# Last quad's outputs by tiles of 128 queries, another order in the first batch, and the last quads masked by TensorE

## What was changed

The last quad's weighing, eviction, turning, reciprocal, scaling, turning back, projection and addition are done for tiles of 128 queries in alternating banks, and the last batch's output is stored in four parts. The projection of the seventh batch's output moves from unit 4 of the last quad to behind the weighing, now at unit 6, in another bank, and the last two additions of expert results go behind its addition. Quads 29, 30 and 31 get their mask from TensorE. In the first batch, batch 1's first projection and its ropes move ahead of the spreading, four filler matmuls follow it, batch 2's moments and normalising move into the spreading and the first row maxima, and GpSimd sets the spreading matrices with 6 copies, no longer 18, ahead of keeping batch 0's rows.

```diff
@@ -60,7 +60,7 @@
     A_AT = [0, 1, 2, 3, 4, 5, 5, 6, 7, 8, 9]
     AHEAD = 7
-    WARM = 16
+    WARM = (16, 4)
     A_AT_FIRST = [2, 3, 3, 4, 5, 5, 6, 7, 8, 8, 9]
@@ -79,9 +79,9 @@
     SCATTERS = [(k, t) for k in range(2) for t in range(NT)]
     SCATTER_FROM, SCATTER_TO = ROUTED + 18, EXPERT_AT[0] - 12
-    MASKED_BY_PE = range(8, 15)
-
-    FFN_AT = [(2, 0), (2, 2), (2, 4), (2, 8), (3, 0), (3, 1), (3, 7), (3, 8)]
+    MASKED_BY_PE = [*range(8, 15), 29, 30, 31]
+
+    FFN_AT = [(2, 0), (2, 2), (2, 4), (2, 8), (3, 0), (3, 1), (3, 9), (3, 10)]
     ZEROED = [(0, 0, 5), (0, 1, 6), (0, 2, 6)]
     assert (C, S, TS, QUADS, HJ, B, E) == (P, 512, 4, 4, 4, 8, 8)
...
@@ -408,9 +409,13 @@
             sp.wait_ge(s["zrow_zero"], 1)
             for b in range(B):
                 body(b)
-            for b in range(B):
+            for b in range(B - 1):
                 store_out(b)
-            sp.wait_ge(s["out_stored"], 16 * B)
+            for t in range(TS):
+                sp.wait_ge(s["tile_added"], t + 1)
+                i = (B - 1) * TS + t
+                sp.dma_start(ot[:, i, :], rest[:, i, :]).then_inc(s["out_stored"], 16)
+            sp.wait_ge(s["out_stored"], 16 * (B - 1 + TS))
         @block.vector
@@ -602,10 +607,8 @@
             def finish_add(b):
                 dve.wait_ge(s["out_ready"], b + 1)
-                if is_last(b):
-                    dve.wait_ge(s["ffn_added"], B)
                 r = res[:, b * S:(b + 1) * S]
-                v.tensor_tensor(r, bank_o[:], r, ALU.add).then_inc(s["res_added"], 1)
+                v.tensor_tensor(r, (bank_misc if b == B - 2 else bank_o)[:], r, ALU.add).then_inc(s["res_added"], 1)
             def add_ffn(b):
                 dve.wait_ge(ffn_loaded[b % 4], 16 * (b // 4 + 1))
@@ -625,6 +628,26 @@
                     dve.wait_ge(s["eo_added"], 16 * TS * E)
                 v.tensor_tensor(otok[:].rearrange("p (t h d) -> p t h d", t=TS, h=HEADS)[:, :, 4 * j:4 * j + 4, :],
                                 turned[:, :, :, 0:DK], rec.broadcast_to([P, TS, 4, DK]), ALU.mult).then_inc(s["o_scaled"], 1)
+
+            def scale_tile(t):
+
+
+                turned = bank_a[t % 2][:, 0:P].rearrange("p (h r) -> p h r", h=4)
+                rec = o_rec[:, 4 * t:4 * t + 4].rearrange("p (h r) -> p h r", h=4)
+                dve.wait_ge(s["tile_turned"], t + 1)
+                if t == 0:
+                    dve.wait_ge(s["o_scaled"], QUADS - 1)
+                v.reciprocal(rec, turned[:, :, DK:DK + 1]).then_inc(s["tile_recip"], 1)
+                dve.wait_ge(s["tile_recip"], t + 1)
+                v.tensor_tensor(otok[:].rearrange("p (t h d) -> p t h d", t=TS, h=HEADS)[:, t, 12:16, :],
+                                turned[:, :, 0:DK], rec.broadcast_to([P, 4, DK]), ALU.mult).then_inc(s["tile_scaled"], 1)
+
+            def add_tile(t):
+                dve.wait_ge(s["tile_projected"], t + 1)
+                if t == 0:
+                    dve.wait_ge(s["ffn_added"], B)
+                r = res[:, (B - 1) * S + t * P:(B - 1) * S + (t + 1) * P]
+                v.tensor_tensor(r, bank_b[t % 2][:, 0:P], r, ALU.add).then_inc(s["tile_added"], 1)
             def weigh(e):
@@ -727,12 +750,14 @@
                                 add_ffn(FFN_AT.index((j, a)))
                             if j > 1 and a == 3:
                                 scale_o(j - 2)
+                            if j == 3 and a == 10:
+                                scale_o(2)
                         if b > 0:
                             if (j, a) == (1, 9):
                                 finish_recip(b - 1)
                             if (j, a) == (2, 9):
                                 finish_norm(b - 1)
-                            if (j, a) == (3, PROJECT + 2):
+                            if (j, a) == (3, 8 if last else PROJECT + 2):
                                 finish_add(b - 1)
             moments(0)
@@ -757,27 +782,31 @@
             v.tensor_copy(maskb[:], amask).then_inc(s["masks_cast"], 1)
             dve.wait_ge(s["ident_loaded"], 16)
             v.tensor_copy(identb[:], ident[:]).then_inc(s["masks_cast"], 1)
+            ropes_first(1, 0, bank_proj, bank_misc)
             for m in range(1, len(LED), 2):
                 dve.wait_ge(s["spread_ready"], m + 1)
                 rows, found = first_rows(m)
                 v.tensor_copy(rows, found).then_inc(s["placed_dve"], 1)
+                if m == 1:
+                    moments(2)
             for a in range(NA):
                 rowmax(0, 0, a)
+                if a == 3:
+                    normalise(2)
                 if a == 8:
                     keep_logits(0)
             negate(0, 0)
-            for w in range(2):
-                ropes_first(1, w, bank_proj, bank_misc)
-            moments(2)
+            ropes_first(1, 1, bank_proj, bank_misc)
             for a in range(AHEAD):
                 rowmax(0, 1, a)
-                if a == 2:
-                    normalise(2)
             for b in range(B):
                 body(b)
-            scale_o(2)
-            scale_o(3)
-            finish_add(B - 1)
+            for t in range(3):
+                scale_tile(t)
+            add_tile(0)
+            scale_tile(3)
+            for t in range(1, TS):
+                add_tile(t)
         @block.gpsimd
@@ -878,19 +907,20 @@
             p.memset(spread[:], 0.0).then_inc(s["ones_set"], 1)
             pool.wait_ge(s["sums_init"], 2)
             root(0)
-            keep_xn(0)
-            root(1)
             pool.wait_ge(s["ident_loaded"], 16)
             pool.wait_ge(s["ones_set"], 2)
             channels = ident[:].rearrange("p (d h) -> p h d", h=HEADS)[:, 0:4, :]
             for i in range(PARTS):
-                for w in range(2):
-                    rows = spread[:, w, i].rearrange("p h (i d k) -> p h i d k", i=PARTS, k=PARTS)
-                    for copy in range(PARTS):
-                        taken = rows[:, :, i, :, copy] if w == 0 else rows[:, :, copy, :, i]
-                        p.tensor_copy(taken, channels).then_inc(s["spread_set"], 1)
+                rows = spread[:, 0, i].rearrange("p h (i d k) -> p h i d k", i=PARTS, k=PARTS)[:, :, i]
+                taken = channels.rearrange("p h (d o) -> p h d o", o=1).broadcast_to([P, 4, DK, PARTS])
+                p.tensor_copy(rows, taken).then_inc(s["spread_set"], 1)
+                rows = spread[:, 1, i].rearrange("p h (i d k) -> p h i d k", i=PARTS, k=PARTS)[:, :, :, :, i]
+                taken = channels.rearrange("p h (o d) -> p h o d", o=1).broadcast_to([P, 4, PARTS, DK])
+                p.tensor_copy(rows, taken).then_inc(s["spread_set"], 1)
+            keep_xn(0)
+            root(1)
             keep_xn(1)
             root(2)
             for w in range(2):
...
@@ -1048,7 +1078,7 @@
                         if g == 0 and u < 2:
                             part(1, u, 1)
                         side(n)
-                        if u == EVICT_O:
+                        if u == (7 if last and j == 3 else EVICT_O):
                             if j > 0:
                                 evict_o(b, j - 1)
                             elif b > 0:
@@ -1084,12 +1114,24 @@
                 part(1, w, 0)
             for b in range(B):
                 body(b)
-            evict_o(B - 1, 3)
-
-            act.wait_ge(s["out_ready"], B - 1)
-            act.wait_ge(s["ot_ready"], 1)
-            a.copy(oT[:], bank_proj[:]).then_inc(s["ot_copied"], 1)
-
+            def copy_tile(t):
+                act.wait_ge(s["tile_weighed"], t + 1)
+                if t == 0:
+                    act.wait_ge(s["o_turned"], 2)
+                a.copy(osb[:, 1, t * P:(t + 1) * P], (bank_o, bank_misc)[t % 2][:, 0:P]).then_inc(s["tile_copied"], 1)
+
+            def copy_turned(t):
+                act.wait_ge(s["ot_ready"], t + 1)
+                if t == 0:
+                    act.wait_ge(s["out_ready"], B - 1)
+                a.copy(oT[:, t * P:(t + 1) * P], (bank_a[2], bank_proj)[t % 2][:, 0:P]).then_inc(s["ot_copied"], 1)
+
+            for t in range(3):
+                copy_tile(t)
+            copy_turned(0)
+            copy_tile(3)
+            for t in range(1, TS):
+                copy_turned(t)
         @block.tensor
@@ -1202,12 +1244,12 @@
                 ins.then_inc(s["o_turned"], 1)
             def project_o(b):
-                if is_last(b):
-                    pe.wait_ge(s["ot_copied"], 1)
-                else:
-                    pe.wait_ge(s["on_ready"], b + 1)
+                pe.wait_ge(s["on_ready"], b + 1)
+                if b == B - 2:
+                    pe.wait_ge(s["eh_relu"], HJ * E)
+                bank = bank_misc if b == B - 2 else bank_o
                 for i in range(TS):
-                    ins = t.matmul(bank_o[:, i * P:(i + 1) * P], oT[:, i * P:(i + 1) * P], wo[:], start=True, stop=True)
```

(118 more changed lines are left out.)

## What the kernel has to compute

```python
xn = _layernorm(x)                      # x: (8, 512, 128)
q, k, v = xn @ Wq, xn @ Wk, xn @ Wv     # 16 heads of 8 channels
q, k = _apply_rope(q), _apply_rope(k)
scores = einsum('bhqd,bhkd->bhqk', q, k) / dk ** 0.5
attn = softmax(where(causal, scores, -inf))
attention = einsum('bhqk,bhkd->bhqd', attn, v) ... @ Wo
...
logits = relu(xn @ rw1 + rb1) @ rw2 + rb2
vals, ids = top_k(logits, 2); probs = softmax(vals)
disp = rows of xn put in the slots of their experts (CAP = 512)
h = relu(einsum('enc,ech->enh', disp, ew1) + eb1[:, None, :])
eo = einsum('enh,ehc->enc', h, ew2) + eb2[:, None, :]
ffn = eo[ids, pos] * (probs * keep), summed over the two experts
return x + attention + ffn
```

## Where the time went without the edit

| what | before |
|---|---|
| median of 3 runs | 502.9 us (502.53 to 509.58) |
| the profiled execution's own time | 502.17 us |
| its span in the trace | 499.8 us |
| TensorE matmul busy | 451.6 us (90%) |
| VectorE busy | 349.3 us (70%) |
| ScalarE busy | 286.2 us (57%) |
| GpSimd busy | 255.8 us (51%) |
| chain that ended last | TensorE 66%, VectorE 13%, ScalarE 7%, issue 7% |

### Its profile

One profiled execution on the slowest core, in us unless ns is written; L12 is line 12 of the kernel. 1 busy time (PEld: TensorE's weight loads), 2 busy tenths in 40 slices (PEclk: granted clock), 3 DMA queues, 4 the chain that ended last, 5 costly groups with the idle time before them and its releaser, 6 DMA issues.

```text
span 499.8 us, 9450 instructions
## 1 busy us (share of the span) xinstructions
PE 451.6 (90%) x3311; PEld 249.6 (50%) x3311; DVE 349.3 (70%) x757; ACT 286.2 (57%) x547; POOL 255.8 (51%) x430
## 2 busy tenths in 40 slices
PE   7786899999987799999988999999799999999784
PEld 3343444554543344555554566565566465764242
DVE  6678687676588968877977787667675766667351
ACT  1423477666763457666757766558464656555441
POOL 5204364343451278777784336556454737456540
PEclk9898899999997989999999999999899999999669
DMA  8370355532222333444456258256445627243390
GB/s 222 110 146 5 117 160 149 153 102 70 70 73 78 100 94 95 127 121 138 123 154 169 72 157 213 58 143 165 106 106 153 160 67 183 75 86 62 87 258 23
DMA packets 63545, 59.35 MB, mean 119 GB/s; under 512 B 10322, under 2 KB 51974, under 8 KB 63498
## 3 DMA queue, kind: packets, MB, share of 16 engines
q1 hardware_dynamic: 55648, 54.99, 38.6%
q0 software_dynamic: 6656, 3.38, 5.4%
q10 hardware_dynamic: 1194, 0.38, 0.3%
HBM read 34.57 MB, written 26.90 MB: 123 GB/s over the span
## 4 chain that ended last, share of the span: by engine, by line
PE 66%; DVE 13%; ACT 7%; issue 7%; DMA 3%; POOL 2%; SPq 1%; POOLq 0%; DVEq 0%; ACTq 0%
PE bank L1190 14%; PE bank L1171 11%; PE bank L1151 10%; PE bank L1236 6%; PE bank L1228 5%; PE bank L1111 4%; DVE rmax L578 4%; PE bank L1156 4%; ACT probs L1032 3%; PE bank L1133 2%; PE bank L1118 2%; PE bank L1210 2%; PE bank L1358 1%; DVE dsp L449 1%; PE bank L1127 1%
## 5 line engine op out<-in xcount | busy, mean ns | idle before, releaser
L578 DVE TENSOR_REDUCE rmax<-bank 128x1 f32<-128x384 f32 (+3 forms) x352 | 213.5, 635 | 95.0 <-PE bank L1156 93.6
L1032 ACT ACTIVATE probs<-bank 128x512 f32<-128x512 f32 x320 | 185.5, 602 | 140.1 <-PE bank L1171 116.1
L856 POOL TENSOR_SCALAR_AFFINE_SELECT probs<-probs 128x256 f32<-128x256 f32 (+1 forms) x250 | 102.7, 528 | 162.0 <-ACT probs L1032 161.4
L1151 PE MATMUL bank<-K,Q 72*128 72x512 bf16 (+3 forms) x512 | 125.9, 304 | 12.1 <-DVE rmax L578 11.2
L1171 PE MATMUL bank<-Q,K 74*128 74x512 bf16 (+3 forms) x512 | 126.1, 310 | 10.6 <-ACT probs L1032 9.9
L1156 PE MATMUL bank<-maskb,identb 128*128 128x128 bf16 (+2 forms) x352 | 86.9, 247 | 0.0
L1190 PE MATMUL bank<-probs,vaug 128*32 128x512 f32 (+3 forms) x1024 | 82.4, 466 | 1.3 <-POOL probs L856 1.3
L1171 PEld LDWEIGHTS bank<-Q,K 74*128 74x128 bf16 x512 | 45.1, 100 | 74.8 <-ACT probs L1032 33.8
L826 POOL DMA_INDIRECT slot_rows<-xrow,slot x64 | 63.9, 998 | 22.5 <-issue 17.3
L1151 PEld LDWEIGHTS bank<-K,Q 72*128 72x128 bf16 x512 | 43.1, 99 | 42.0 <-DVE rmax L578 20.3
L1190 PEld LDWEIGHTS bank<-probs,vaug 128*32 128x32 f32 x1024 | 31.6, 115 | 52.1 <-issue 42.6
(11 more groups left out here) (142 smaller groups left out, 436.4 us busy)
## 6 DMA issues: line engine op xcount, KB each, us to landing
Q<-q_dram SPq DMA_DIRECT2D x31, 288.0 KB
K<-k_dram SPq DMA_DIRECT2D x93, 96.0 KB
o_dram<-osb SPq DMA_DIRECT2D x28, 256.0 KB, 4.5
q_dram<-parts SPq DMA_DIRECT2D x8, 384.0 KB
k_dram<-parts SPq DMA_DIRECT2D x24, 128.0 KB
ffn_rows<-w2s SPq DMA_DIRECT2D x9, 256.0 KB, 3.6
slot_rows<-w2s SPq DMA_DIRECT2D x8, 264.0 KB, 4.3
dsp<-slot_rows SPq DMA_DIRECT2D x8, 264.0 KB, 3.6
```

The lines of the kernel that those rows point to most:

```text
L578: v.tensor_reduce(rmax[:, j % 2, :].rearrange("p (h t) -> p h t", t=TS)[:, heads[0]:heads[-1] + 1, qt], bank_a[n % 3][:, 0:len(heads) * ke ...
L856: p.affine_select(out=tile, in_=tile, compare_op=ALU.is_ge, fill=0.0, base=0, pattern=[[0, tiles], [1, P]], channel_multiplier=-1).then_in ...
L1032: a.activation(probs[:, j % 2, u * 512:(u + 1) * 512], bank_b[u % 2][:], ACT.Exp, scale=SCALE).then_inc(s["exp_done"], 1)
L1151: t.matmul(bank[:, i * keys:(i + 1) * keys], Q[0:MROW, j, h, qt * P:(qt + 1) * P], K[0:MROW, j, h, 0:keys], start=(i == 0), stop=False, sk ...
```

## A guess before measuring

TensorE was taken to bound most of the kernel (90% busy), the change acting on its hold-ups and the tail. Terms 5.5 + 2 + 3 - 1.5 + 3.5 = 12.5 us took 502.9 to about 490.5 us, range 485.5 to 496.

## Timing with the edit

Faster: a run takes 4.1% less time than it did.

The changed kernel took 481.96 us (median of 5 runs, 481.80 to 485.16) against 502.9 us: the ratio is 0.9589, 95% interval 0.9538 to 0.964. The forecast was 490.5 us with a range of 485.5 to 496.

The account below looks back on a forecast made before the run.

Parts of the forecast that it names:

- the size of the first batch: First batch: earlier normalising and projection cut TensorE's waits, less VectorE and ScalarE losses; net 5.5 us with a little from the clock.
- the normalising of batch 2: First batch: done earlier on VectorE, where GpSimd should be idle, it removes some 3.5 us of TensorE's 3.88 us wait.
- the projection moved into an earlier wait of TensorE: First batch: batch 1's first projection moves into a TensorE wait ahead of the spreading; another 2 us gained.
- VectorE's added work: First batch: about 3 us of VectorE work between evictions, and ScalarE perhaps waiting for GpSimd's splits; 1 us lost.
- a little: First batch: a small gain from the clock, included in the net 5.5 us without a size of its own.
- The normalising: the mechanism: First batch: batch 2's normalising on VectorE took 4.28 us beside GpSimd's rope sums, against 1.18 us at kernel's start.
- The last negation: Last quads: a tiny VectorE operation takes 2.56 us beside GpSimd's masks, TensorE waits 2.06 us; without them 2 us gained.
- The rest of the last quads: Last quads: 3 us gained from less slow-clock time and the moved projection, minus 1.5 us for masks on TensorE.
- the clock and the moved projection: Last quads: less time near 1.2 GHz after the pause, and no earlier batch's projection ahead of the last scores; 3 us.
- the masks on TensorE: Last quads: TensorE pays about 0.1 us for each of 30 masked units, partly while waiting for exponentials; minus 1.5 us.
- The tail: From the last weighing to the span's end: whole-width steps overlap by tiles, some fixed cost per hop remaining; 3.5 us gained.
- a wait for GpSimd's masks of 1.25 us: Tail: this GpSimd wait of 1.25 us goes, as part of the 3.5 us gain.

## Review

### Why the prediction was right in direction and fell short in size

**The main cause.** The change removes pauses of TensorE behind slow or late VectorE work in two separate places, and with them stretches at the lower clock; at the very end it passes the last results on in tiles. With the first batch's changes alone the kernel took 1.8% less (ratio 0.9819, about 9.1 us); with the end's changes alone 1.5% less (0.985, about 7.5 us); with only the router's two banks exchanged 0.6% less (0.9943, interval 0.9887 to 0.9999). The product of the three ratios is 0.9617, within the interval of the whole change's 0.9589 (0.9538 to 0.964), so the parts add up as far as the runs can tell.

In the traces the change can be followed at VectorE's negations of each quad's row maxima (a quad is four heads of one batch, 32 in all). The changed kernel is 7.9 us ahead at the second, 7.8 at the last but one, 9.6 at the last, 13.2 at the last exponential and 16.4 at the end. The median gained 20.9 us. Of the 4.5 us that the traces do not have, 3.2 are there because the traced execution was that much slower than the median of its kernel.

**The step that failed most: the size of the first batch.** The prediction put it at 5.5 us net: 3.5 from the normalising of batch 2, 2 from the projection moved into an earlier wait of TensorE, 1 lost to VectorE's added work, and "a little" from the clock, which by the sum is 1 us. Alone it gave about 9.1 us (interval of the ratio: 5 to 13 us), and in the trace of the whole change the second quad's row maxima were negated 7.9 us earlier. From the first quad's negation to the second's it was 18.5 to 19.1 us in the four traces with the old first batch and 11.4 us in the three with the new one. The loss of 1 us did not come: the first quad was negated at 34.8 to 37.5 us in the old ones and at 35.1 to 36.6 us in the new ones. TensorE's wait for the normalising, 3.88 us, went whole. The projection that no longer stands there is worth 2.1 us (1.07 and 1.02 us). The clock gave more than the prediction had for it: the matmuls from that wait to the second negation took 7.1 us at 0.66 of the clock before, and 5.5 us at 1.00 where, with the normalising alone put back at its old place, the wait was only 1.57 us. That is 1.6 us. An estimate from these rows is 3.9 + 2.1 + 1.6 = 7.6 us of the 7.9.

How the gain is shared out depends on the order in which the parts are taken. With only the moments and the normalising of batch 2 put back at their old place, the second quad came 1.75 us later and not 3.5, since TensorE then waited 1.57 us there and not 3.88: the rest of the new order had already shortened that wait.

**The normalising: the mechanism.** That VectorE was slowed by GpSimd was right. It took 4.28 us while GpSimd worked without a gap, 2.07 us where GpSimd paused 0.49 us for ScalarE, and 1.11 us where GpSimd was idle. In the kernel before, each of its four instructions ended 0.08 us after one of GpSimd's four. The Trainium skill, page "SBUF — State Buffer", section "SBUF: two separate sides", calls the port pair that both engines share an exclusive lock and not a split of bandwidth: for VectorE instructions of some kinds, whoever starts first holds it for a whole instruction. These durations agree with blocking. The size of the delay was set by how long GpSimd's instructions followed on one another. A single VectorE instruction can be held up over several of them: the last negation in the kernel before took 2.56 us, and no instruction of GpSimd beside it took as much as 1 us.

**The last negation: right.** The prediction took about 2 us off for a tiny VectorE operation of 2.56 us slowed by GpSimd's masks. It took 0.17 us in the three traces in which TensorE masks the last quads and the last results go in tiles, 0.17 us too with only the masks moved, and 2.55 us with the masks back on GpSimd. TensorE's wait of 2.04 to 2.06 us went and came back with it; from the negation before it to this one the changed kernel took 1.8 us less.

**The rest of the last quads: the size not settled.** The prediction had 3 us for the clock and the moved projection, less 1.5 us for the masks on TensorE. From the last negation to the last exponential the kernel before took 22.7 us at 0.62 of the clock, the changed one 19.1 us at 0.91: 3.6 us and not 1.5. With the end's changes alone it was 17.3 us at 1.00. But with the first batch's changes alone, where this code is that of before, it was 19.1 us at 0.82 as well, so single traces do not give the size. By time, the end's changes alone gave about 7.5 us (interval of the ratio: 5 to 10 us), and the prediction's terms for the end (2 for the negation, 3, less 1.5, and 3.5 for the tiles) come to 7.0.

What the runs do show is that neither half does it by itself. With the masks alone TensorE ran into the next wait (1.75 us ahead of the projection) and into the lower clock behind it, the stretch took 22.0 us, and the whole kernel gained nothing that could be measured (0.9971, interval 0.9925 to 1.0017). With the whole change but for the masks, which GpSimd made again, the stretch took 20.8 us at 0.67, and the kernel was 2.8% faster than before and not 4.1%. What the masked units cost by themselves was not timed. In the trace of the whole change a mask matmul puts off the next start by 0.06 us (128 columns) or 0.11 us (256), an estimate of 2.7 us for the thirty before what TensorE's waits hide.

**The tail: right in size.** 3.5 us were forecast for the tiles of 128 queries. From the last exponential to the end of the span it was 11.0 us before and 7.8 us after: 3.2 us. The prediction also counted on a wait for GpSimd's masks of 1.25 us. In tiles, with the masks back on GpSimd, the tail took 8.3 us, so they are worth 0.5 us there. In whole widths they are worth nothing: with only the masks moved to TensorE the tail took 11.0 us again, and the same 1.25 us were a wait for ScalarE's eviction. In the kernel before, the mask and the eviction had ended at the same time, 489.23 us.

**The term that was missing.** The prediction did not count the exchange of the router's banks. Before, TensorE's matmuls waited 2.5 us in 4 places for the logits of the batch before; with the banks exchanged that wait is gone, but the wait for ScalarE's copy rose from 0.5 to 1.8 us. What remains for the time is 0.6%, which is hardly clear of no difference.

**What stays open.** The one trace of the whole change is of an execution of 485.16 us, and the other four took 481.80 to 482.34 us. In that trace TensorE waits for the first expert's loads:

```profile
264.40 1.09 PE L1259 MATMUL bank<-ident,dsp 128*128 128x128 f32 x4 [3.28 <-DMA b2s<-in_L_ffn_eb_dram]
```

These loads are issued after GpSimd's 64 scattering transfers. TensorE had drawn 11.3 us ahead of the kernel before by the negation of the 18th quad and was 6.2 us ahead at the next. Being ahead is not the whole reason. The other three traces in which the last results go in tiles have the same wait of 3.0 to 3.3 us, and the one with the end's changes alone has it although it was 0.7 us behind the kernel before at the 18th quad; its load of the expert's second bias took 6.87 us to land, 4.17 before. With the first batch's changes alone TensorE was 8.1 us ahead there and did not wait, and the kernel before waits for no such load in its trace. Why these loads come late, and how much of this the quicker executions lose, was not seen, so the last 3 us between trace and median are not settled.

### What to carry to other kernels

A short VectorE instruction beside an unbroken run of GpSimd instructions can take fifteen times its time (2.55 us for 0.17); look for such outliers ahead of TensorE's pauses, and price with them the stretch at the lower clock that follows. Removing one pause of an engine that works in order may only lead it to the next, as moving the masks alone showed: follow the path to the next wait before counting the gain. Where two parts of a change act in different places, run each alone, and read the trace at landmarks that every version has.

### What the runs showed of the hardware that was not expected

- GpSimd's 64 scattering transfers took much the same time in every trace: from the first to the last issue 86.0 us before, 87.5 us with the whole change, 85.6 us with the first batch alone. A kernel that gains ahead of them gains nothing on this stretch of GpSimd.
- The granted clock was 0.90 from 76.0 to 93.5 us in the trace of the whole change, though TensorE waited for nothing there for longer than 0.73 us; the same work had a clock of 1.00 before (83.8 to 99.6 us), with a wait of 0.77 us at the same matmul, and took 1.7 us less.
- The same code at the end took 22.7 us or 19.1 us to the last exponential (the kernel before, and the one with the first batch alone), at a granted clock of 0.62 or 0.82. A single trace is not enough to price a stretch whose clock can differ.
